# Two units of attention values in split float16 instead of float32, and the skip part of two groups moved later

**Profile.** The page is one execution under the profiler, slowest core; times in us unless marked ns, Lnnn a source line. Parts: engine busy times, 40 slices in busy tenths (PEclk is TensorE's granted clock), DMA queues, the critical chain, the costliest instruction groups (busy, mean ns, idle before and its releaser), DMA issues.

```text
span 271.9 us, 5919 instructions; the slowest of 8 cores (268.9 to 271.9 us)
## 1 busy us (share of the span) xinstructions
PE 234.8 (86%) x2238; PEld 162.8 (60%) x2238; DVE 204.6 (75%) x543; ACT 189.8 (70%) x298; POOL 167.7 (62%) x140
## 2 busy tenths in 40 slices
PE   0156879899979999999999999997999998996884
PEld 0155546687845677677776787785788544442132
DVE  0795898958898978878888787872558997999133
ACT  2039473567869788989899898969964666757550
POOL 0047558656059879997989879896785010575600
PEclk9999999999999999999999999999999999999799
DMA  3999999000000000430003300024006000012243
GB/s 55 280 277 284 287 183 169 12 0 2 0 0 2 2 0 5 67 54 0 2 2 56 62 2 0 4 44 76 2 2 114 6 0 0 4 41 75 76 147 127
DMA packets 13820, 17.13 MB, mean 63 GB/s; under 512 B 3456, under 2 KB 12928, under 8 KB 13792
## 3 DMA queue, kind: packets, MB, share of 16 engines
q1 hardware_dynamic: 11392, 13.54, 20.0%
q0 software_dynamic: 2112, 3.15, 7.2%
q10 hardware_dynamic: 288, 0.07, 0.1%
HBM read 10.46 MB, written 3.15 MB: 50 GB/s over the span
## 4 chain that ended last, share of the span: by engine, by line
PE 66%; issue 8%; POOL 8%; DVE 7%; ACT 7%; DMA 2%; ACTq 0%; POOLq 0%; DVEq 0%
PE ps L600 9%; PE ps L547 7%; PE ps L707 7%; PE ps L633 5%; PE ps L635 5%; PE ps L637 5%; PE ps L630 5%; PE ps L584 5%; PE ps L732 3%; PE ps L741 3%; DMA ident<-in_ident 2%; PE ps L556 2%; PE ps L757 2%; PE ps L521 2%; ACT vq L893 2%
## 5 line engine op out<-in xcount | busy, mean ns | idle before, releaser
L1598 POOL TENSOR_TENSOR pool<-pool 128x1024 f16<-128x1024 f32 x46 | 99.8, 2196 | 17.4 <-ACT pool L968 17.2
L1257 DVE TENSOR_REDUCE mxp<-ps 128x1 f32<-128x512 f32 x96 | 64.4, 689 | 11.6 <-PE ps L547 9.9
L968 ACT ACTIVATE pool<-ps 128x1024 f32<-128x1024 f32 x56 | 56.9, 1032 | 1.3 <-PE ps L600 1.3
L964 ACT ACTIVATE pool<-ps 128x1024 f16<-128x1024 f32 x46 | 47.4, 1030 | 13.0 <-PE ps L600 12.9
L633 PE MATMUL ps<-vs,pool 128*128 128x97 f16 x368 | 52.8, 206 | 0.4 <-DVEq L1186 0.4
L635 PE MATMUL ps<-vs,pool 128*128 128x96 f16 x368 | 52.7, 207 | 0.0
L637 PE MATMUL ps<-vs,pool 128*128 128x97 f16 x368 | 52.6, 205 | 0.0
L1006 ACT ACTIVATE pool<-ps,gelu_scale 128x512 f32<-128x512 f32 x48 | 31.0, 691 | 19.7 <-PE ps L732 19.6
L635 PEld LDWEIGHTS ps<-vs,pool 128*128 128x128 f16 x368 | 35.8, 97 | 6.8
L633 PEld LDWEIGHTS ps<-vs,pool 128*128 128x128 f16 x368 | 35.5, 97 | 5.8 <-issue 0.9
L547 PE MATMUL ps<-ks,qs 96*128 96x512 bf16 x96 | 36.5, 382 | 0.5 <-DVE mxp L1257 0.4
(11 more groups left out here) (179 smaller groups left out, 462.6 us busy)
## 6 DMA issues: line engine op xcount, KB each, us to landing
xtok<-in_xtok SPq DMA_DIRECT2D x7, 768.0 KB, 14.2
xtok<-shift_row POOLq DMA_DIRECT2D x4, 768.0 KB, 6.7
out<-xtok SPq DMA_DIRECT2D x3, 768.0 KB, 3.6
wide<-in_x SPq DMA_DIRECT2D x8, 192.0 KB, 13.0
xtok<-in_xtok SPq DMA_DIRECT2D x4, 192.0 KB, 6.9
out<-xtok SPq DMA_DIRECT2D x4, 192.0 KB, 2.0
wp_raw<-in_w_proj_t SPq DMA_DIRECT2D x1, 576.0 KB, 8.2
fc_raw<-in_fc_t SPq DMA_DIRECT2D x3, 192.0 KB, 10.2
```

Of the source, the lines that this page charges most:

```text
L964: act.activation(p_hi[:, i % RING, :].rearrange("p (h n) -> p h n", h=KPU), scores, ACT.Exp, scale=SCALE).then_inc(high_act, 1)
L968: act.activation(p32[:, i % RING, :].rearrange("p (h n) -> p h n", h=KPU), scores, ACT.Exp, scale=SCALE).then_inc(exp_done, 1)
L1257: v.tensor_reduce(mxp[:, t, c:c + 1], ps[:, MAX_BANKS[n % 2], :], AX.X, ALU.max).then_inc(mx_free, 1)
L1598: g.tensor_tensor(p_lo[:, i % RING, :], p32[:, i % RING, :], p_hi[:, i % RING, :], ALU.subtract).then_inc(low_pool, 1)
```

**Timings so far.**

| what | value |
| --- | --- |
| median of three runs | 273.89 us |
| the profiled execution | 273.73 us, span 271.9 us on its slowest core |
| spans of the eight cores | 268.9 to 271.9 us |
| TensorE matmul busy | 234.8 us, 86% of the span |
| VectorE busy | 204.6 us, 75% |
| ScalarE busy | 189.8 us, 70% |
| GpSimd busy | 167.7 us, 62% |
| chain that ended last | TensorE 66%, issue 8%, GpSimd 8%, VectorE 7%, ScalarE 7%, DMA 2% |
| `low_part` (L1598), GpSimd, x46 | 99.8 us busy, 2196 ns each |

**Computes.**

```python
def conv(x):                                   # x: 4 x 384 x 64 x 64, N = 4096 positions
    xn = layernorm(x[:, :96]) * ln_w + ln_b
    q, k, v = split(bn(w_qkv @ xn), [16, 16, 96])
    attn = softmax(q.T @ k * 16 ** -0.5)       # 4096 x 4096 for each image
    xm = relu(concat([v @ attn.T, x[:, 96:]])) # the last 288 channels are the "skip" part
    return bn(w_proj @ xm)                     # 384 x 384

x = x + conv(_ln_c(x))
t = tokens(x)
h = gelu(_ln_t(t) @ kron(c_fc_1, c_fc_2).T)    # 384 -> 1536
t = t + h @ kron(c_proj_1, c_proj_2).T         # 1536 -> 384
```

**Modification.** Units 12 of groups 2 and 3 leave `FULL`: they are computed like most others, with a second exponential, a subtraction on GpSimd and float16 matmuls. The skip part of group 2 moves from group 2 into group 3 (Relus in units 8 to 11, copy in 12, subtraction in 13), its `shift_residual` from (3, 5) to (3, 14). The skip part of group 3 leaves the attention loop: the Relus stand behind gelus 0 to 3, the copy behind gelu 4, the subtraction on GpSimd behind the first root, and `shift_residual(3)` behind that. Group 1 stays as it was.

```diff
-FULL = ((14,), (6, 12, 14), (6, 12, 14), (6, 12, 14))
+FULL = ((14,), (6, 12, 14), (6, 14), (6, 14))
...
-SKIP_RELU_AT, SKIP_HIGH_AT, LOW_SKIP_AT = (1, 4, 7, 10), 12, 13
-SHIFT_RESIDUAL_AT = {(1, 5): 0, (2, 5): 1, (3, 5): 2}
+SKIP_TILES_AT = {(1, 1): (1, 0), (1, 4): (1, 1), (1, 7): (1, 2), (1, 10): (1, 3),
+                 (3, 8): (2, 0), (3, 9): (2, 1), (3, 10): (2, 2), (3, 11): (2, 3)}
+SKIP_HIGH_AT, LOW_SKIP_AT = {(1, 12): 1, (3, 12): 2}, {(1, 13): 1, (3, 13): 2}
+LAST_SKIP_AT, LAST_SKIP_HIGH_AT = (0, 1, 2, 3), 4
+SHIFT_RESIDUAL_AT = {(1, 5): 0, (2, 5): 1, (3, 14): 2}
...
-                if g > 0 and i in SKIP_RELU_AT:
-                    skip_tile(g, SKIP_RELU_AT.index(i))
-                if g > 0 and i == SKIP_HIGH_AT:
-                    skip_high(g)
+                if (g, i) in SKIP_TILES_AT:
+                    skip_tile(*SKIP_TILES_AT[g, i])
+                if (g, i) in SKIP_HIGH_AT:
+                    skip_high(SKIP_HIGH_AT[g, i])
...
                         gelu(q, j)
+                    if n in LAST_SKIP_AT:
+                        skip_tile(NG - 1, LAST_SKIP_AT.index(n))
+                    if n == LAST_SKIP_HIGH_AT:
+                        skip_high(NG - 1)
...
-                if gq > 0 and i == LOW_SKIP_AT:
-                    low_skip(gq)
+                if (gq, i) in LOW_SKIP_AT:
+                    low_skip(LOW_SKIP_AT[gq, i])
                 if (gq, i) in SHIFT_RESIDUAL_AT:
                     shift_residual(SHIFT_RESIDUAL_AT[gq, i])
+            rstd_c(0, 0)
+            low_skip(NG - 1)
             shift_residual(NG - 1)
-            rstd_c(0, 0)
             rstd_c(1, 1)
```

**Outcome.** Change in run time: +1.5%.

The changed kernel takes 277.68 us (median of five runs, 277.08 to 279.61) against 273.87 us before: a ratio of 1.0151, with a 95% interval of 1.0112 to 1.0190. It is slower by 3.8 us, and outside the range that was given. Now and then an execution of any of these kernels takes up to 302 us, with the cores of one half of the chip at a lower clock; ratios and intervals leave such executions out, medians do not.

A forecast was written before the change was run, and what follows sets the result against it. The prediction took TensorE to bound the kernel from 160 us to the loop's end, apart from one stretch at 180 to 187 us. Terms -0.65 + 0.2 + 0.5 = +0.05 us gave 273.7 us, within 272.5 to 274.9 us.

The forecast's parts named there:

- Each unit that leaves float32 gives back 0.7 us of TensorE: Units 12 of groups 2 and 3: values take 1.06 us split instead of 1.76 us in float32, giving back 0.7 us each.
- In group 2 that gain arrives: Group 2: a new 2.2 us GpSimd subtraction stands in for the leaving 2.37 us low_skip; gain taken as 0.65 us.
- In group 3 GpSimd, fuller than before, makes the first root 0.3 us late: Group 3: busy GpSimd starts group 0's root as late as before or 0.3 us later, losing unit 12's 0.7 us; +0.2 us.
- In phase C the turn of group 3 waits 0.5 us for the skip part: Phase C: skip part ready at about 219.8 us, turn_input(3) came at 219.36 us; TensorE waits some 0.5 us.
- The strongest way to slower: Both late joints cost more: group 0's root 1 us through DMA slowing a subtraction, turn_input(3) 1.3 us; about 275.3 us.

**Why the prediction was wrong.**

It forecast 273.7 us, about no change; the kernel takes 277.68 us, 3.8 us more than before.

**The main cause.** In these traces VectorE's instructions with two large inputs in SBUF do not run beside GpSimd's elementwise instructions: whichever is second waits. The float32 unit 12 of group 2 had left GpSimd idle for 1.66 us, and the VectorE instruction that makes `wp_lo` (the low half of the projection's weights) ran in that hole in 1.41 us. With the hole filled it takes 3.03 us, the maxima behind it come late, and TensorE gets 1.67 of 3 us of work at 160 us: 1.5 us on every core. On one core of eight, the slowest, the clock also falls to 0.66 over the 5 us that follow, which costs that core 1.6 us more; the longest core without the drop is only 0.4 us shorter. With that one instruction moved to a place where GpSimd is idle, the changed kernel takes 275.57 us, 2.1 of the 3.8 us less; the same move in the kernel before changes nothing (273.98 us). The second part of the same cause lies at the end of group 3, where the moved subtraction of the skip part and the one behind it shut out two centrings of VectorE (2.11 and 1.18 us instead of 0.60 us each, on the seven cores that kept their clock); with that skip part moved earlier in group 3 the stretch to the first root is 2.0 us shorter, 26.2 instead of 28.2 us, though the total of 277.24 us does not show it. With both moved the kernel takes 273.67 us, a ratio of 0.9991 to before (0.9966 to 1.0017).

This is also what the Trainium skill states, in "SBUF — State Buffer", section "Who interferes with whom": a VectorE instruction with two SBUF inputs contends with a GpSimd instruction that reads SBUF, and the one that loses blocks fully instead of slowing down. The traces agree: 1.41 against 3.03 us for `wp_lo`, centrings that end 0.4 us behind GpSimd's end, and no change in the reductions from PSUM (0.69 us).

Point by point:

- *Each unit that leaves float32 gives back 0.7 us of TensorE.* Right. Free of the shut-out, the stretch of group 2 shrank from 17.74 to 17.06 us, that of group 3 from 26.93 to 26.21 us.
- *In group 2 that gain arrives, because one GpSimd subtraction of 2.2 us replaces another of 2.37 us.* This is the step that failed. The sums of work were equal; the places were not. What moved was the idle time of GpSimd, and VectorE needed it. The term was -0.65 us; the stretch that holds the unit measured +0.83 us (the one before it gained 0.16), and the clock behind the hole added 1.6 us on the slowest core. The rows for it were there: a hole of 1.66 us ahead of the subtraction at 160.07 us, and `wp_lo` inside it.
- *In group 3 GpSimd, fuller than before, makes the first root 0.3 us late; +0.2 us in all.* Sign right, size and reason wrong: +1.26 us. GpSimd was not busy but idle for 1.4 us ahead of the root. It waited for VectorE's variance, which GpSimd's own subtractions had held up.
- *In phase C the turn of group 3 waits 0.5 us for the skip part.* Right: TensorE starts that turn 0.47 us later, 0.1 us behind the end of the skip part's subtraction. From the first root to the last the kernel takes 0.49 us more, and it takes those 0.49 us with the skip part moved alone too.
- *The strongest way to slower: the first root 1 us late because a DMA slows a subtraction, the turn 1.3 us late, 275.3 us.* With its own terms this adds up to 275.5 us, and it lies above the upper end of the range, 274.9 us. The first root did come over 1 us late, but by the shut-out of VectorE; the turn was only 0.47 us late. The largest loss, in group 2, was in none of the terms, and neither was a clock drop behind a hole of TensorE.

Up to the last root the sum over cores that kept their clock is -0.16 + 0.83 + 1.26 + 0.49 = 2.4 us; with the 1.6 us of the clock it is 4.0 us on the slowest core. That this is near the 3.8 us measured is partly luck: the slowest cores before and after differ by 1.1 us in how soon they got there and by 0.6 us in what follows, and the longest core without the drop ends 0.4 us sooner. In all five executions of the changed kernel the longest or equally long core has a mean clock of 0.981 or 0.975, below the 0.986 to 0.988 of others, which fits such a drop; but some shorter cores have 0.943 to 0.962, and where the clock fell was seen in one execution only.

What stays open: why the clock fell on some cores and not on others with the same hole, and what makes up the 2.1 us that the kernel loses with only the two units changed and the skip part left in place (276.02 us). On its cores that kept their clock the stretches up to the last root add up to 0.3 us more than before; three of eight had a clock drop at 189 us, behind idle time that the kernel before has too. Such drops alone do not explain the 2.1 us: the kernel before with `wp_lo` moved had them on three of eight cores as well, at 273.98 us. With both moves, at 273.67 us, five of eight cores have such a drop there; what the kernel would take without it was not measured.

**What to carry to other kernels.**

Count two engines that exclude each other as one resource: before filling an engine's idle time, list what its partner ran in that time. Look for VectorE instructions with two SBUF inputs next to GpSimd work, and compare the duration of equal instructions in two places of a trace: the profile counts the wait as busy time (VectorE was busy 209.8 us instead of 204.6 with the same 543 instructions). One that is longer than its twin by about the rest of a GpSimd instruction has probably been shut out. It matters only where the chain runs through it: in phase C a centring of 2.46 us instead of 0.60 delayed nothing. Where such an instruction has slack, move it to a place where GpSimd waits for somebody else, and look there again after every later move.

**What was not expected of the hardware.**

- The shut-out works both ways. GpSimd's subtraction of 2.13 us takes 3.42 us in the kernel before, beside VectorE's 1.81 us for the low part of `fc1`, which has only 32 of 128 partitions, and ends 2.0 us behind it.
- A centring that was shut out ends 0.4 us behind the GpSimd instruction that it waited for (three times: 0.42, 0.43 and 0.41 us), though by itself it takes 0.60 us.
- Equal holes, different clocks: with TensorE busy for 1.67 of 3 us, one core of eight fell to 0.66 of the clock and the others stayed at 1.00. The time is that of the slowest core, so such a drop can cost the program more than the hole: in the changed kernel with the skip part of group 2 moved earlier, the core with the drop had a span of 275.9 us and the next longest 273.2 us; in the changed kernel it was 275.5 and 275.1 us.
